# A graph attention kernel: VectorE compares a loaded row of node numbers to make the turned one-hot, in place of TensorE's turning and ScalarE's copies, in two of the three layers

## The chip, the cores and the metric

The kernel runs on one core of a Trainium2 chip. The metric is the device time of one launch in microseconds (us). A core has a matrix engine (TensorE, PE in the profile), a vector engine (VectorE, DVE), an activation engine (ScalarE, ACT), a general engine (GpSimd, POOL) and a queue engine (SyncE, SP). Each works through its own program in order, and they wait for each other by semaphores. PEld is TensorE's loading of weights, which runs beside its matmuls.

## The reference, cut to what matters

```python
# 50000 nodes, 256 features, 8 heads of 32, 75000 edges sorted by dst (each node has one edge to itself)
def _gat_layer(x, W, al, ar, b, src, dst, apply_act):
    h = (x @ W).reshape(N_NODES, HEADS, HEAD_DIM)
    el = jnp.einsum('nhd,hd->nh', h, al)
    er = jnp.einsum('nhd,hd->nh', h, ar)
    e = jax.nn.leaky_relu(el[src] + er[dst], negative_slope=NEG_SLOPE_ATTN)
    m = jax.ops.segment_max(e, dst, num_segments=N_NODES)
    ex = jnp.exp(e - m[dst])
    s = jax.ops.segment_sum(ex, dst, num_segments=N_NODES)
    a = ex / s[dst]
    msg = h[src] * a[:, :, None]
    out = jax.ops.segment_sum(msg, dst, num_segments=N_NODES)
    ...                                   # + b; leaky_relu in all but the last layer

h = relu(layernorm(x));  x = x + three _gat_layers of h      # the change is in the first two
h = relu(layernorm(x));  x = x + dot-product attention over the same edges, by source node
```

## The kernel before, in words

The nodes are laid out in 392 blocks of 128. Seven blocks are a batch, so a layer has 56 batches (`NBATCH`). The stages follow each other: constants and weights; sorting the edges into their blocks, beside the first layer norm and its product with W (tiles named `order_...`, up to about 606 us); graph layer 0 (to about 1475 us); graph layer 1 (to about 2355 us); graph layer 2 with its residual (to about 3150 us); the q, k and v products; the dot-product layer. Layers 0 and 1 are the function `gat_layer`; both have tiles named `gat_...`.

For each block there are up to 128 edges that do not go from a node to itself. `graph.local` holds, for each edge (partition) and block (column), the node of the block that the edge belongs to. From it VectorE makes the one-hot matrix, edges by nodes, for seven blocks at once (`OneHot.make`, L1031). TensorE uses it in two ways:

- `add_up` (L1271) multiplies the one-hot with the gathered and weighted rows, which sums the messages of each node.
- `spread_er` (L1261) needs it turned, nodes by edges, to give each edge the `er` of its node. TensorE turns it by a product with the identity (`OneHot.turn`, L1040, four blocks and then three, through one PSUM bank), and ScalarE copies the bank to `cols` (`OneHot.copy`, L1047).

The work of a block n after that: `weigh` (VectorE L1158, messages times weights), `add_up` (TensorE L1271), `weigh_own` (VectorE L1166), `average` (VectorE L1174), `turn_mean` (TensorE L1280), `shift` (ScalarE L1345), `leak` (VectorE L1181), `multiply` with the next layer's W (TensorE L1289), `finish` (ScalarE L1354, L1355). Each engine's order is written out by hand in its function `batch`: the slot b of a batch on VectorE holds `weigh` of block b+4, `leak` of b+1, `weigh_own` and `average` of b+3; on TensorE it holds `add_up` of b+3, `multiply` of b and `turn_mean` of b+2 (the helper `ahead` does the counting). Between them stand the steps of the edge softmax for the next two batches (class `EdgeSoftmax`: `turn` L952, `turn_back` L996, `invert` L1002, and others), and the one-hot of the batch three ahead, in slot 4 of VectorE. The turning stands in TensorE's slots 0 and 1. `average` and `multiply` of neighbouring blocks share two PSUM banks and two buffers each, so the engines can't drift apart by more than two blocks.

GpSimd gathers the source rows by indirect DMA, one per block, four batches ahead (L1092). SyncE loads the rows of the nodes themselves (`load_own`, L1105) and the `walls` of the softmax (L929), and stores the results (L1111). Batches run in a hardware loop of four batches a turn (`over_batches`); the first batches of a layer are handled by the functions `first`, the last four by code after the loop.

## Time and profile before

| | |
|---|---|
| median of 3 runs | 5248.55 us (5244.57 to 5249.78) |
| the profiled execution | 5240.44 us, with a span of 5238.8 us |
| mean granted TensorE clock | 0.976 of full speed |
| TensorE busy (matmul) | 4876.1 us, 93% of the span |
| VectorE busy | 4676.3 us, 89% |
| ScalarE busy | 2112.3 us, 40% |
| GpSimd busy | 2105.4 us, 40% |
| the 16 DMA engines, mean | 49.9% for SyncE's queue, 15.5% for GpSimd's |

A duration in the profile is that of one instruction from start to end. On VectorE and TensorE instructions overlap at their ends: the next one starts before the last one's end is recorded. So the cost of an instruction on its engine is the distance from its start to the start of the next one (its pitch), which is less than its duration, and a busy share near 100% does not say that there is no wait in between. Where an instruction waits, its start stands later than the pitch of the one before it.

### The profile page before, as it was taken

Reading aid. Unit: us, or ns where it says so; the run is one execution under the profiler, and the core shown is the slowest. Engines: PE = TensorE matmul, PEld = TensorE weight load, DVE = VectorE, ACT = ScalarE, POOL = GpSimd, SP = SyncE. Lnnn points to the kernel's source line nnn. Section 1 sums busy time; section 2 is a strip of 40 time slices with the busy share of each in tenths; the row PEclk is TensorE's granted clock in tenths of the full one; section 3 lists DMA queues with packets and bytes.
Section 4 is the critical chain, followed back from the end, with each engine's and each line's share of the span. In section 5 each row is a group of like instructions: output and inputs, shape, how many; then the busy total and the mean of one; then the engine's idle time right before and its main releaser. Section 6 shows DMA issues by size and latency. Waiting matters only on the chain. (4 is left out here: it accounts for less than half of the span.)

```text
span 5238.8 us, 107088 instructions
## 1 busy us (share of the span) xinstructions
PE 4876.1 (93%) x23802; PEld 3584.3 (68%) x23802; DVE 4676.3 (89%) x14090; ACT 2112.3 (40%) x7228; POOL 2105.4 (40%) x1778
## 2 busy tenths in 40 slices
PE   4999799999989999997899897999999988999998
PEld 3777577777767777775666664555555556888887
DVE  7998699999979999997888886888888878999998
ACT  2565355555545555551111112333333323444443
POOL 0001344444444444426555541122112116777774
PEclk9999899999989999998999998999999998999999
DMA  4666454545445545437777775767677758999997
GB/s 134 204 219 209 132 159 155 161 155 159 147 130 163 157 155 163 154 124 225 239 239 241 239 215 188 230 226 233 223 236 231 228 204 226 248 242 246 241 246 158
DMA packets 928150, 1032.31 MB, mean 197 GB/s; under 512 B 78344, under 2 KB 845184, under 8 KB 928008
## 3 DMA queue, kind: packets, MB, share of 16 engines
q1 hardware_dynamic: 787448, 846.49, 49.9%
q0 software_dynamic: 140560, 184.23, 15.5%
q8 instruction: 52, 0.85, 0.1%
q14 instruction: 90, 0.74, 0.0%
HBM read 691.90 MB, written 469.55 MB: 222 GB/s over the span
## 5 line engine op out<-in xcount | busy, mean ns | idle before, releaser
L1092 POOL DMA_INDIRECT kept_rows<-table,gat_place x784 | 813.7, 1038 | 932.8 <-DVE gat_mean L1174 631.0
L1929 PE MATMUL qkv_product<-w_qkv,qkv_hidden_t 128*128 128x256 f32 (+1 forms) x3136 | 1079.8, 487 | 19.3 <-DVE qkv_rows L1819 18.3
L1289 PE MATMUL gat_p_next<-kept_w_gat,gat_mean_t 128*128 128x280 f32 x3136 | 880.9, 403 | 0.0
L1929 PEld LDWEIGHTS qkv_product<-w_qkv,qkv_hidden_t 128*128 128x128 f32 x3136 | 566.4, 191 | 254.3 <-issue 190.9
L1289 PEld LDWEIGHTS gat_p_next<-kept_w_gat,gat_mean_t 128*128 128x128 f32 x3136 | 577.5, 190 | 151.4 <-DVE gat_mean_t L1181 41.1
L1768 POOL TENSOR_TENSOR kept_rows<-qkv_xin,b_o_row 128x1792 f32<-128x1792 f32 x56 | 224.3, 4006 | 937.1 <-DMA out<-kept_rows 873.6
L1428 POOL DMA_INDIRECT kept_rows<-table,gat_place x392 | 427.0, 1089 | 377.9 <-DVE gat_x_rows L1514 176.0
L1997 POOL DMA_INDIRECT kept_rows<-kv_table,dot_place x392 | 448.4, 1144 | 248.9 <-DVE dot_mean L2105 107.6
L1354 ACT COPY gat_out_rows<-gat_p_next 128x264 f32<-128x264 f32 x784 | 297.4, 379 | 602.4 <-PE gat_p_next L1289 602.4
L1271 PE MATMUL gat_p_sum<-kept_rows,gat_onehot 128*128 128x264 f32 x1568 | 504.3, 404 | 20.5 <-DVE kept_rows L1158 3.1
L1345 ACT ACTIVATE gat_mean_t<-gat_p_mean,kept_b_col 128x128 f32<-128x128 f32 x1568 | 496.0, 372 | 52.1 <-PE gat_p_mean L1280 45.8
L1819 DVE TENSOR_TENSOR qkv_rows<-qkv_product,b_qkv_row 128x256 f32<-128x256 f32 (+1 forms) x784 | 398.8, 550 | 120.4 <-PE qkv_product L1929 117.0
L701 PE MATMUL order_p_product<-kept_w_gat,order_hidden_t 128*128 128x280 f32 x1568 | 438.9, 403 | 0.6 <-ACT order_hidden_t L659 0.6
L1783 ACT COPY qkv_hidden_t<-qkv_turned 128x256 f32<-128x256 f32 x392 | 146.2, 373 | 713.8 <-PE qkv_turned L1919 713.8
L2214 PE MATMUL dot_p_next<-kept_w_o,dot_mean_t 128*128 128x256 f32 x1568 | 403.6, 380 | 1.2 <-ACT dot_out_rows L2283 1.2
L1174 DVE TENSOR_TENSOR gat_mean<-gat_p_sum,kept_rows 128x256 f32<-128x256 f32 x784 | 330.8, 422 | 28.9
L1181 DVE SCALAR_TENSOR_TENSOR gat_mean_t<-gat_mean_t 128x256 f32<-128x256 f32 x784 | 326.6, 417 | 19.1 <-ACT gat_mean_t L1345 3.5
L1597 PE MATMUL gat_p_sum<-kept_rows,gat_onehot 128*128 128x264 f32 x784 | 272.7, 430 | 73.3 <-DVE kept_rows L1500 73.2
L2214 PEld LDWEIGHTS dot_p_next<-kept_w_o,dot_mean_t 128*128 128x128 f32 x1568 | 296.5, 190 | 50.2 <-issue 5.6
L1166 DVE SCALAR_TENSOR_TENSOR kept_rows<-gat_p_sum,kept_rows 128x256 f32<-128x256 f32 x784 | 321.1, 410 | 2.0 <-PE gat_p_sum L1271 2.0
L1047 ACT COPY gat_onehot_t<-gat_p_turn 128x512 f32<-128x512 f32 x336 | 179.1, 533 | 354.9 <-PE gat_p_turn L1040 354.9
L1158 DVE TENSOR_TENSOR kept_rows<-kept_rows,gat_weight 128x256 f32<-128x256 f32 x784 | 317.2, 405 | 0.0
(261 smaller groups left out, 9966.1 us busy)
## 6 DMA issues: line engine op xcount, KB each, us to landing
kept_rows<-table SPq DMA_DIRECT2D x168, 896.0 KB, 5.1
table<-gat_out_rows SPq DMA_DIRECT2D x112, 924.0 KB, 4.3
kv_table<-qkv_rows SPq DMA_DIRECT2D x56, 1792.0 KB, 9.5
table<-order_rows_out SPq DMA_DIRECT2D x56, 924.0 KB, 4.2
q_table<-qkv_rows SPq DMA_DIRECT2D x56, 924.0 KB, 4.3
kept_er<-q_table SPq DMA_DIRECT2D x56, 924.0 KB
x<-gat_x_rows SPq DMA_DIRECT2D x56, 896.0 KB, 5.0
dot_own_v<-kv_table SPq DMA_DIRECT2D x56, 896.0 KB, 9.3
```

The lines of the kernel that those rows point to most:

```text
L701: last = nc.tensor.matmul(p_product[n % 2][:, 0:WCOLS], hidden_t[:, n % RP, c, :], k.w_gat[:, 0, c, :], start=(c == 0), stop=(c == 1))
L1092: pool.indirect_dma_start(rows[:, a.s, b, 0, :], None, table_in, bass.IndirectOffsetOnAxis(place[:, a.s, b:b + 1], 0), bounds_check=N - 1, ...
L1174: dve.tensor_tensor(mean[:, q], p_sum[q][:, 0:F], rows[:, a.s, b, 1, 0:F], ALU.add).then_inc(averaged, 1)
L1181: dve.scalar_tensor_tensor(out=v, in0=v, scalar=SLOPE_ACT, in1=v, op0=ALU.mult, op1=ALU.max).then_inc(activated, 1)
L1271: nc.tensor.matmul(p_sum[q][:, 0:ROW], hot.rows[:, a.s, b, :], rows[:, a.s, b, 0, :], start=True, stop=True).then_inc(summed, 1)
L1289: last = nc.tensor.matmul(p_next[q][:, 0:WCOLS], mean_t[:, ring(a, b), c, :], k.w_gat[:, layer + 1, c, :], start=(c == 0), stop=(c == 1))
L1345: last = nc.scalar.activation(mean_t[:, ring(a, b), c, :], p_mean[:, c * P:(c + 1) * P], ACT.Identity, bias=k.b_col[:, layer, c:c + 1])
L1428: pool.indirect_dma_start(rows[:, a.s, b, 0, :], None, table_in, bass.IndirectOffsetOnAxis(place[:, a.s, b:b + 1], 0), bounds_check=N - 1, ...
L1819: last = dve.tensor_tensor(rows[m][:, a.q, b, 0:cols], product[m][r][:, 0:cols], bias, ALU.add)
L1929: last = nc.tensor.matmul(product[m][out][:, 0:cols], hidden_t[:, r, c, :], w[:, c, :], start=(c == 0), stop=(c == 1))
L1997: pool.indirect_dma_start(rows[:, a.s, b, 0:KV], None, kv_table, bass.IndirectOffsetOnAxis(place[:, a.s, b:b + 1], 0), bounds_check=N - 1, ...
L2214: last = nc.tensor.matmul(p_next[:, 0:F], mean_t[:, ring(a, b), c, :], k.w_o[:, c, :], start=(c == 0), stop=(c == 1))
```

## The change

In `gat_layer` the class `OneHot` is replaced by `ComparedOneHot`. Its `make` is the same. For the turned form a row of the numbers in `local` is stored in device memory while the edges are sorted, as bf16 (`graph.nodes`, one row of 128 edges a block). SyncE loads the seven rows of a batch into all 128 partitions (`load_nodes`, 1792 bytes a partition, two buffers), and VectorE compares them with the partition's own number (`k.node`, one value a partition) in one instruction of 896 elements (`make_turned`). `cols` now holds two batches of seven blocks. The layer 2 and the dot-product layer keep `OneHot`.

```diff
@@ make_constants (POOL)
+            pool.iota(k.node[:], pattern=[[1, 1]], base=0, channel_multiplier=1,
+                      allow_small_or_imprecise_dtypes=True).then_inc(filled, 1)
-            pool.wait_ge(filled, 2)
+            pool.wait_ge(filled, 3)
@@ sort_and_project (POOL stores the rows; DVE makes them in the chain behind L613)
+                pool.dma_start(graph.nodes[0:3 * P, :].rearrange("(i p) c -> p i c", p=P), nodes[:, g, 0:3, :]).then_inc(stored, 16)
+                pool.dma_start(graph.nodes[3 * P:NBK, :], nodes[0:NBK - 3 * P, g, 3, :]).then_inc(stored, 16)
...
             ch.link(dve.tensor_scalar(local, local, float(P), None, ALU.min))
+            ch.link(dve.tensor_copy(nodes[:], local))
@@ new
+class ComparedOneHot:
+    def __init__(self, nc, k, s, graph):
+        self.rows = s.sb("onehot", [P, RG, BATCH, P])
+        self.cols = s.sb("onehot_t", [P, 2, BATCH, P])
+        self.nodes = s.sb("nodes", [P, 2, BATCH * P], BF16)
...
+    def load_nodes(self, sp, a):
+        sp.dma_start(self.nodes[:, a.q, :], self.graph.nodes[bass.ds(a.i * BATCH, BATCH), :].rearrange(
+            "(o b) e -> o (b e)", o=1).to_broadcast([P, BATCH * P])).then_inc(self.loaded[a.q], 16)
+
+    def make_turned(self, dve, a):
+        dve.wait_ge(self.loaded[a.q], (a.pairs + 1) * 16)
+        dve.tensor_scalar(self.cols[:, a.q].rearrange("p b e -> p (b e)"), self.nodes[:, a.q, :], self.k.node[:], None,
+                          ALU.is_equal).then_inc(self.made_t, 1)
@@ gat_layer, SP: first() and batch()
+                for h in range(2):
+                    hot.load_nodes(sp, Batch(0, h))
+                for h in range(2, RG):
+                    sp.wait_ge(hot.made_t, h - 1)
+                    hot.load_nodes(sp, Batch(0, h))
                 for h in range(RG):
                     sp.wait_ge(averaged, (h + 1) * BATCH)
                     load_own(Batch(0, h))
...
                     soft.load_walls(sp, a.plus(RG))
+                    sp.wait_ge(hot.made_t, a.i + 3)
+                    hot.load_nodes(sp, a.plus(RG))
@@ gat_layer, DVE: first() and batch()
+                for h in range(3):
+                    if h == 2:
+                        dve.wait_ge(spread, 2)
+                    hot.make_turned(dve, Batch(0, h))
...
+                    if b == 6 and after >= 3:
+                        dve.wait_ge(spread, (a.i + 2) * 2)
+                        hot.make_turned(dve, a.plus(3))
                     ahead(weigh_own, a, b, 3, after)
@@ gat_layer, PE
             def spread_er(a, g):
-                pe.wait_ge(hot.copied, a.i * 2 + (g + 1))
+                pe.wait_ge(hot.made_t, a.i + 1)
...
-                    if b == 0 and after >= 2:
-                        hot.turn(pe, a.plus(2), 0)
                     if b == 1 and after >= 2:
                         spread_er(a.plus(2), 0)
-                        hot.turn(pe, a.plus(2), 1)
@@ gat_layer, ACT
-                    if b == 0 and after >= 2:
-                        hot.copy(act, a.plus(2), 0)
-                    if b == 1 and after >= 2:
-                        hot.copy(act, a.plus(2), 1)
```

Line numbers move by 8 to 47. On TensorE, slots 0 and 1 of a batch within the loop held this before (`gat_p_turn` is the turning, `gat_p_er` the spreading of `er`, `gat_p_next` the product with W):

```order
L1289 MATMUL gat_p_next<-kept_w_gat,gat_mean_t 128x280 x2
L1037 REGISTER_ALU
L1038 ISA
L1040 MATMUL gat_p_turn<-kept_ident,gat_onehot 128x128 x4
L1276 REGISTER_ALU
L1278 REGISTER_ALU
L1280 MATMUL gat_p_mean<-kept_ident,gat_mean 128x128 x2
...
L1261 MATMUL gat_p_er<-kept_er,gat_onehot_t 128x16
L1040 MATMUL gat_p_turn<-kept_ident,gat_onehot 128x128 x3
L992 ISA
L996 MATMUL gat_p_soft<-kept_ident,gat_powers 128x56 x3
```

and hold this now:

```order
L1336 MATMUL gat_p_next<-kept_w_gat,gat_mean_t 128x280 x2
L1323 REGISTER_ALU
L1325 REGISTER_ALU
L1327 MATMUL gat_p_mean<-kept_ident,gat_mean 128x128 x2
...
L1308 MATMUL gat_p_er<-kept_er,gat_onehot_t 128x16
L1000 ISA
L1004 MATMUL gat_p_soft<-kept_ident,gat_powers 128x56 x3
```

The seven turnings are gone; the transposes of the mean follow the product directly, and those of the softmax follow the spreading.

On VectorE, from slot 6 of a batch into slot 0 of the next, this stood before (`gat_mean_t` is written by `leak`, `kept_rows<-gat_p_sum` by `weigh_own`, `gat_mean` by `average`):

```order
L1158 TENSOR_TENSOR kept_rows<-kept_rows,gat_weight 128x256
L1181 SCALAR_TENSOR_TENSOR gat_mean_t<-gat_mean_t 128x256
L1164 REGISTER_ALU
L1166 SCALAR_TENSOR_TENSOR kept_rows<-gat_p_sum,kept_rows 128x256
L1174 TENSOR_TENSOR gat_mean<-gat_p_sum,kept_rows 128x256
```

and this stands now:

```order
L1198 TENSOR_TENSOR kept_rows<-kept_rows,gat_weight 128x256
L1221 SCALAR_TENSOR_TENSOR gat_mean_t<-gat_mean_t 128x256
L1291 REGISTER_ALU
L1077 ISA
L1078 TENSOR_SCALAR gat_onehot_t<-gat_nodes,kept_node 128x896
L1204 REGISTER_ALU
L1206 SCALAR_TENSOR_TENSOR kept_rows<-gat_p_sum,kept_rows 128x256
L1214 TENSOR_TENSOR gat_mean<-gat_p_sum,kept_rows 128x256
```

The comparison is inserted between `leak` and `weigh_own`, and everything of VectorE behind it moves back by its pitch.

## Rows read from the trace of the kernel before

**Rows 1.** Busy us by engine, 700 to 1400 us: PE, PEld, DVE, ACT, POOL, then PEclk.

```profile
700.00:1400.00 700.00, 692.50 (x3824) 548.87 (x3823) 663.41 (x2029) 395.05 (x1474) 333.88 (x324) 1.00 0.51 158
```

**Rows 2.** One line, 700 to 1400 us: ns min/median/max, first and last start.

```profile
L1031 DVE TENSOR_TENSOR gat_onehot<-kept_iota,kept_local x46: 1076/1082/1084, 705.2 to 1389.0; 128x896 f32<-128x896 f32 x46
```

**Rows 3.** Timeline of VectorE, one batch: start, duration, line, tiles [idle before].

```profile
1009.13 1.08 DVE L1031 TENSOR_TENSOR gat_onehot<-kept_iota,kept_local 128x896 f32<-128x896 f32 x1
...
1011.44 0.40 DVE L1181 SCALAR_TENSOR_TENSOR gat_mean_t<-gat_mean_t 128x256 f32<-128x256 f32 x1
...
1013.21 0.41 DVE L1181 SCALAR_TENSOR_TENSOR gat_mean_t<-gat_mean_t 128x256 f32<-128x256 f32 x1
1013.55 0.41 DVE L1166 SCALAR_TENSOR_TENSOR kept_rows<-gat_p_sum,kept_rows 128x256 f32<-128x256 f32 x1
...
1015.20 0.39 DVE L1181 SCALAR_TENSOR_TENSOR gat_mean_t<-gat_mean_t 128x256 f32<-128x256 f32 x1
...
1017.89 0.42 DVE L1174 TENSOR_TENSOR gat_mean<-gat_p_sum,kept_rows 128x256 f32<-128x256 f32 x1
1018.64 0.51 DVE L1002 RECIPROCAL gat_inverse<-gat_p_soft 128x56 f32<-128x56 f32 x1 [0.32 <-PE gat_p_soft L996]
...
1020.66 0.42 DVE L1174 TENSOR_TENSOR gat_mean<-gat_p_sum,kept_rows 128x256 f32<-128x256 f32 x1
1021.21 0.21 DVE L1142 TENSOR_TENSOR gat_logit<-kept_rows,gat_p_er 128x56 f32<-128x56 f32 x1
...
1023.16 0.41 DVE L1158 TENSOR_TENSOR kept_rows<-kept_rows,gat_weight 128x256 f32<-128x256 f32 x1
1023.64 0.42 DVE L1181 SCALAR_TENSOR_TENSOR gat_mean_t<-gat_mean_t 128x256 f32<-128x256 f32 x1
1024.32 1.08 DVE L1031 TENSOR_TENSOR gat_onehot<-kept_iota,kept_local 128x896 f32<-128x896 f32 x1
```

**Rows 4.** Timeline of ScalarE in the same batch.

```profile
1022.97 0.64 ACT L1345 ACTIVATE gat_mean_t<-gat_p_mean,kept_b_col 128x128 f32<-128x128 f32 x2
```

**Rows 5.** Timeline of TensorE in the same batch (neighbours of a kind merged).

```profile
1011.89 1.21 PE L1289 MATMUL gat_p_next<-kept_w_gat,gat_mean_t 128*128 128x280 f32 x4
...
1014.90 0.60 PE L1040 MATMUL gat_p_turn<-kept_ident,gat_onehot 128*128 128x128 f32 x4
1015.34 0.38 PE L1280 MATMUL gat_p_mean<-kept_ident,gat_mean 128*128 128x128 f32 x2
...
1016.00 1.11 PE L1289 MATMUL gat_p_next<-kept_w_gat,gat_mean_t 128*128 128x280 f32 x4
1016.95 0.96 PE L1261 MATMUL gat_p_er<-kept_er,gat_onehot_t 128*128 x8
1017.76 0.52 PE L1040 MATMUL gat_p_turn<-kept_ident,gat_onehot 128*128 128x128 f32 x3
1018.21 0.39 PE L996 MATMUL gat_p_soft<-kept_ident,gat_powers 56*128 56x56 f32 x3
```

**Rows 6.** VectorE's groups by line and form: count, busy us, mean ns.

```profile
L555 DVE TENSOR_SCALAR order_before<-order_start,order_pair 128x513 bf16<-128x513 f32 x4 | 1.7, 481 | 0.0
L419 DVE TENSOR_SCALAR order_sides<-order_bit 128x896 f32<-128x896 int32 x1 | 0.6, 628 | 0.0
```

**Rows 7.** Timeline of VectorE, where four L555 stand behind each other.

```profile
464.40 1.66 DVE L555 TENSOR_SCALAR order_before<-order_start,order_pair 128x513 bf16<-128x513 f32 x4
```

**Rows 8.** Timeline of VectorE, the batch in which the loop turns.

```profile
1059.56 0.42 DVE L1174 TENSOR_TENSOR gat_mean<-gat_p_sum,kept_rows 128x256 f32<-128x256 f32 x1
1060.12 0.28 DVE L979 TENSOR_TENSOR gat_with_own<-gat_powers 56x128 f32<-56x128 f32 x1
```

**Rows 9.** Timeline of VectorE at the start of layer 0.

```profile
618.20 0.21 DVE L1142 TENSOR_TENSOR gat_logit<-kept_rows,gat_p_er 128x56 f32<-128x56 f32 x1 [9.11 <-DMA kept_rows<-table,gat_place]
```

**Rows 10.** Timeline of GpSimd in the batch of rows 3 and in a later one.

```profile
1018.49 1.00 POOL L1092 DMA_INDIRECT kept_rows<-table,gat_place  x1 [6.11 <-DVE gat_mean L1174]
...
1043.38 1.17 POOL L1092 DMA_INDIRECT kept_rows<-table,gat_place  x1 [0.30 <-issue]
```

More of the change, by code:

```diff
@@ L117, in __init__ @@
         self.iota_f = s.sb("iota", [P, P])
+        self.node = s.sb("node", [P, 1])
         self.ones_b = s.sb("ones_b", [P, P], BF16)
@@ L142, in __init__ @@
         self.edges = dram(f"edges{tag}", (2 * P + 2, P))
+        self.nodes = dram(f"nodes{tag}", (NBK, P), BF16)
 MIDDLE = 196 * P
@@ L227, in sort_and_project @@
         both = s.sb("both", [P, NG, BC, WALL + 1])
+        nodes = s.sb("nodes", [P, NG, BC, P], BF16)
         p_cross = [s.ps(f"p_cross{i}", [P, 512]) for i in range(2)]
@@ L330, in _ @@
                                                 bounds_check=2 * P + 1, oob_is_err=False).then_inc(fetched, 16)
-            for i, n in enumerate((16 * NG * BC * 2, 64, 64)):
+            for i, n in enumerate((16 * NG * BC * 2, 64, 128)):
                 k.pool_count[i] += n
@@ L1048, in copy @@
                             self.p_turn[:, 0:n * P]).then_inc(self.copied, 1)
+class ComparedOneHot:
+    def __init__(self, nc, k, s, graph):
+        self.nc, self.k, self.graph = nc, k, graph
+        self.rows = s.sb("onehot", [P, RG, BATCH, P])
+        self.cols = s.sb("onehot_t", [P, 2, BATCH, P])
+        self.nodes = s.sb("nodes", [P, 2, BATCH * P], BF16)
+        self.made, self.made_t = s.sem("hot"), s.sem("hot_t")
+        self.loaded = [s.sem(f"nodes_loaded{i}") for i in range(2)]
+    make = OneHot.make
+    def load_nodes(self, sp, a):
[5 more added lines that the diff above has]
+                          ALU.is_equal).then_inc(self.made_t, 1)
 def gat_layer(nc, k, graph, table_in, layer, table_out):
@@ L1061, in gat_layer @@
         out_rows = s.sb("out_rows", [P, 2, BATCH, ROW])
-        hot = OneHot(nc, k, s, graph)
+        hot = ComparedOneHot(nc, k, s, graph)
         soft = EdgeSoftmax(nc, k, s, graph, 1.0)
@@ L1257, in spread_er @@
             def spread_er(a, g):
-                pe.wait_ge(hot.copied, a.i * 2 + (g + 1))
+                pe.wait_ge(hot.made_t, a.i + 1)
                 for j in range(G0 if g == 0 else BATCH - G0):
                     b = g * G0 + j
-                    last = nc.tensor.matmul(each_er[:, b, :], hot.cols[:, g, j, :],
+                    last = nc.tensor.matmul(each_er[:, b, :], hot.cols[:, a.q, b, :],
                                             k.er[:, bass.ds((a.i * BATCH + b) * (2 * HEADS), 2 * HEADS)],
@@ L1298, in first @@
                 for g in range(2):
-                    hot.turn(pe, a, g)
                     spread_er(a, g)
-                for g in range(2):
-                    hot.turn(pe, then, g)
                 soft.turn(pe, a)
@@ L1359, in first @@
                 a, then = Batch(0, 0), Batch(0, 1)
-                for g in range(2):
-                    hot.copy(act, a, g)
                 copy_own(a)
-                for g in range(2):
-                    hot.copy(act, then, g)
                 soft.exponentiate(act, a)
@@ L2644, in gnn_kernel @@
         k.er = s.sb("er", [P, NBK * 2 * HEADS])
-        by_dst, by_src = (Graph(s, lambda name, shape: nc.dram_tensor(name, shape, F32, kind="Internal").ap(), g)
+        by_dst, by_src = (Graph(s, lambda name, shape, dt=F32: nc.dram_tensor(name, shape, dt, kind="Internal").ap(), g)
                           for g in range(2))
```

4 lines of the change are left out of this document (2 added, 2 removed).

## The prediction

> **What bounds the kernel now.** I read the busy time by stretch first. Between 700 and 1400 us TensorE is busy for 692.50 of 700 us, VectorE for 663.41, ScalarE for 395.05, at the full clock [rows 1]: two engines look full, but these times hide the overlap at the ends of instructions. So the next view is the distance between equal instructions. The one-hots of 46 batches start from 705.2 to 1389.0, 683.8 / 45 = 15.20 us a batch [rows 2]. Third, the timelines of one batch, on both engines, to see where each waits for the other.
>
> VectorE waits in three places [rows 3]. After the `average` at 1017.89 an instruction could start 0.34 later (the distance from 1013.21 to 1013.55), at 1018.23; L1002 starts at 1018.64, for TensorE's softmax transposes: 0.41 of wait. L1142 could start at 1021.00 and starts at 1021.21: 0.21. The `leak` at 1023.64 could start at 1023.50: 0.14, for ScalarE's `shift` (1022.97 to 1023.61, [rows 4]), which waits for TensorE. That is some 0.7 us of slack a batch. TensorE waits just behind the one-hot: its product at 1011.89 needs the `leak` of 1011.44 to 1011.84, starts 0.05 behind its end, and its four parts take 1.21 where undisturbed ones (1016.00) take 1.11, so a wait costs TensorE another 0.10 to get going [rows 3, 5]. So a batch is one path: VectorE from 1023.64 over the one-hot to slot 6, then TensorE to about 1022.6, then ScalarE, then VectorE again. Both parts count, and what decides is where an instruction is taken out or put in.
>
> **What is taken out.** On TensorE four turnings, 1014.90 to 1015.34 = 0.44, and three, 1017.76 to 1018.21 = 0.45 [rows 5]: 0.89 us a batch, in its part of the path. ScalarE's two copies stand beside these and end nobody's wait at the path's end, where ScalarE works on `finish` and `shift`: 0.
>
> **What is put in: the comparison.** No row has its form. L555 is the nearest: a comparison with one value a partition, between a 2-byte and a 4-byte type, 513 elements, 481 ns [rows 6]; four of them last 1.66 us in all, so the pitch is (1.66 - 0.48) / 3 = 0.39 [rows 7]. L419 has 896 elements without a value a partition, 628 ns [rows 6]. The one-hot has 896 elements too and takes 1081 ns [rows 2]. If L419 runs at twice its rate, the 453 ns between them are half of 896 elements: 0.5 ns an element at the faster rate. By that rate the 383 elements more than L555's are 0.2 us, so the comparison has a pitch of 0.39 + 0.20 = 0.59, say 0.60, and lasts 0.68. The bounds are 0.39 below (L555's pitch, for a shorter row of the same kind) and 1.00 above (the one-hot's 1.08, less the 0.09 by which L555's pitch is under its duration). I take 0.60, since L555 and L419 agree on the rate.
>
> **Where it stands.** Between the `leak` at 1013.21 and the `weigh_own` at 1013.55 [rows 3]. What follows moves by 0.60. The next `leak`, at 1015.20, goes to 1015.80 and ends at 1016.19, and the product of TensorE that needs it starts at 1016.24 in place of 1016.00. The turning that is gone ahead of it (0.44) is thus eaten: TensorE comes there early and waits. With the 0.10 for getting going, the spreading starts at 1017.29 in place of 1016.95 and ends 0.81 later, at 1018.10. Now the second turning is gone too. Of its 0.45, three transposes are 0.33 (four took 0.44), and 0.12 is the change to the softmax transposes (`turn_back`); I take it that most of it (0.09) stays. They then start at 1018.19 in place of 1018.21: -0.02; if nothing of it stays, -0.11. From there TensorE does not wait to the end of its part, so ScalarE's `shift` and VectorE's `leak` at 1023.64 come 0.02 earlier.
> VectorE by itself: L1002 can start at 1018.83, 0.19 later than now, L1142 at 1021.19, the `leak` at 1023.48. Its slack of 0.7 takes the 0.60, with 0.1 left. So the path over TensorE decides, at -0.02 a batch.
> One batch of four is different. Where the loop turns, VectorE loses another 0.22 (1059.56 to 1060.12 is 0.56, in place of 0.34, [rows 8]). Today that lies in the wait for L1002, since the mean over 46 batches is that of a single one (15.20 against 15.19). It stands between the comparison and the `leak` of 1015.20, so now it rides on: +0.20 there. The mean is (3 x -0.02 + 0.20) / 4 = +0.035 us, and for 53 batches in each of two layers +3.7 us.
>
> **The rest.** Waits that come with it: SyncE waits for `made_t` before `load_nodes`; behind it in SyncE's queue stands the store. The count it wants was reached a batch earlier (the comparison is made three batches ahead), so 0. VectorE's waits are for a load issued over a batch earlier and a spreading of the batch before: 0. If a load came late, everything of VectorE would stand behind it. DMA engines are at 0.51 [rows 1], and 0.23 MB more a batch is 8% of what is moved: 0. While sorting, the copy of 1024 elements lies in VectorE's chain: L419's 628 ns and 128 elements more, with its wait 0.8. The new constant takes about 0.2. At the start of a layer the three comparisons (1.8 us) stand in a wait of 9.11 us for the first gather [rows 9]: 0. But the loads of the nodes' own rows now follow the first comparisons, and in layer 0 fall beside the gathers: 0 to 3, I take 1. Sum: 3.7 + 0.8 + 0.2 + 1 = about +6 us. The profiled execution took 5240.44 (span 5238.8), so it would be 5246; the median of the runs is 8 above it, and the forecast goes on the median: 5248.55 + 6 = 5254 us.
>
> **A port that two engines share.** In the batch of rows 3 GpSimd's gather at 1018.49 comes after 6.11 us of idle, from 1012.38 on [rows 10]; the comparison at 1013.55 to 1014.2 falls into it. Counted over both layers, 9 of 104 batches have a gather there, as at 1043.38 [rows 10]. If a gather held the comparison up, the mean of half its 1.00 us in 9 batches would be 4.5 us; if the gathers moved on top of it in every batch, 0.5 x 106 = 53 us. The Trainium skill ("SBUF — State Buffer", on who interferes with whom) says that a one-source VectorE operation in a two-port mode and a GpSimd operation lock each other out for the whole instruction. By that rule the cost would lie between those two; without it the sum stands as above.
>
> **The rivals.**
> 1. *TensorE's relief comes through (faster).* The path over TensorE loses the full change-over (-0.11) and the loop's turn stays hidden. Then VectorE alone limits, 0.7 - 0.6 = -0.1 a batch: -11 us, + 2 = 5240; with a comparison at its lower bound of 0.39 both paths lose another 0.21 x 106 = 22 us: 5218. For it: TensorE is the fuller engine [rows 1]. Against: the turning of slot 0 stands just ahead of a product that VectorE now delays, and no row shows 896 elements at such a pitch.
> 2. *VectorE becomes the bound (slower).* The comparison needs two waits and two register computations by VectorE's sequencer. If these are not hidden behind the `leak`, they cost once more what the loop's turn costs, 0.1 to 0.22 a batch: with 0.15, 16 us, 5270. It decides once comparison and waits together exceed about 0.7, VectorE's slack. For it: VectorE has no slack left. Against: register computations stand between many rows at an even 0.34.
> 3. *The comparison runs at one element a cycle, or on the shared port (slower).* Pitch 1.00, +0.40 a batch: 42 us more, 5297. Against: L555 and L419 both run at two.
> 4. *The comparison waits for its load each time.* Then the change loses whole microseconds a batch: over 5350. The loads of `walls` take the same way and nobody waits for them.
>
> **Chances.** The forecast 0.55, rival 1 0.16 (mostly close to 5238), rival 2 0.18, rival 3 with the port 0.10, rival 4 0.01. A measurement of this kernel can tell about 0.2%, 10.5 us: below 5238 is faster, above 5259 slower. The forecast's own range is 5243 to 5259. Faster 0.15, same 0.56, slower 0.29. Leaving a tenth out on either side gives 5236 to 5284.
>
> **What the profile after would show.** Right: a comparison of 0.68 us with 0.60 to the next start; the distance of one-hots 15.15 to 15.25; a wait or a slow start in TensorE's product ahead of the spreading, where there was none; L1002's idle gone or under 0.1; ScalarE's copies gone with no gain from it. Wrong: a distance of 15.1 or less (TensorE's part weighed more than I gave it), or over 15.3 (the comparison or its waits are dearer), an idle of VectorE for `nodes`, or gathers that start under the comparison.

## The result, and the profile after

The changed kernel takes 5375.38 us (median of four runs), the kernel before 5248.27 us, measured beside it. The ratio is 1.0239, with a 95% interval of 1.0219 to 1.0259; it leaves out one run of 5776.77 us at a lower clock, and the other three lie between 5368.25 and 5381.2 us. The prediction said 5254 us, 5236 to 5284: it missed by 121 us, or by 116 from the median of those three (5369.55). The profiled execution of after took 5381.2 us.

**Where the time lies.** The first and the last one-hot of each layer, and the first and the last product of two rows on VectorE in the qkv stage, cut the span into stages. The last column is a kernel of the experiments below: the change with its two side effects undone.

| us | before | after | side effects undone |
|---|---|---|---|
| to the first one-hot | 606.0 | 608.0 | 607.7 |
| layer 0 | 828.5 | 833.4 | 833.4 |
| layer 1 | 831.3 | 937.2 | 833.0 |
| layer 2 | 752.0 | 753.4 | 750.5 |
| qkv stage | 1119.9 | 1143.9 | 1118.4 |
| all the rest | 1101.1 | 1103.7 | 1100.7 |
| span | 5238.8 | 5379.6 | 5243.7 |

Layers 0 and 1 run the same code on the same sizes, and only layer 1 is 105.9 us longer. The qkv stage, which the change does not touch, is 24.0 us longer.

**The steady batch is as predicted.** VectorE's timeline of a batch of layer 0, after (start, duration, engine, line, tiles), answers to [rows 3]:

```profile
1030.67 1.08 DVE L1039 TENSOR_TENSOR gat_onehot<-kept_iota,kept_local 128x896 f32<-128x896 f32 x1
...
1034.77 0.41 DVE L1221 SCALAR_TENSOR_TENSOR gat_mean_t<-gat_mean_t 128x256 f32<-128x256 f32 x1
1035.10 0.67 DVE L1078 TENSOR_SCALAR gat_onehot_t<-gat_nodes,kept_node 128x896 f32<-128x896 bf16 x1
1035.70 0.41 DVE L1206 SCALAR_TENSOR_TENSOR kept_rows<-gat_p_sum,kept_rows 128x256 f32<-128x256 f32 x1
1036.14 0.42 DVE L1214 TENSOR_TENSOR gat_mean<-gat_p_sum,kept_rows 128x256 f32<-128x256 f32 x1
1036.48 0.27 DVE L987 TENSOR_TENSOR gat_with_own<-gat_powers 56x128 f32<-56x128 f32 x1
...
1037.35 0.39 DVE L1221 SCALAR_TENSOR_TENSOR gat_mean_t<-gat_mean_t 128x256 f32<-128x256 f32 x1
...
1040.05 0.42 DVE L1214 TENSOR_TENSOR gat_mean<-gat_p_sum,kept_rows 128x256 f32<-128x256 f32 x1
1040.39 0.50 DVE L1010 RECIPROCAL gat_inverse<-gat_p_soft 128x56 f32<-128x56 f32 x1
...
1044.70 0.41 DVE L1198 TENSOR_TENSOR kept_rows<-kept_rows,gat_weight 128x256 f32<-128x256 f32 x1
1045.16 0.42 DVE L1221 SCALAR_TENSOR_TENSOR gat_mean_t<-gat_mean_t 128x256 f32<-128x256 f32 x1
...
1045.84 1.08 DVE L1039 TENSOR_TENSOR gat_onehot<-kept_iota,kept_local 128x896 f32<-128x896 f32 x1
```

The comparison lasts 0.67 us and the next instruction starts 0.60 behind it. The batch is 1045.84 - 1030.67 = 15.17 us, against 15.19 before. L1010 starts 0.34 behind L1214, so the wait for TensorE that stood there before (L1002 in [rows 3]) is gone. TensorE in the same batch, answering to [rows 5]:

```profile
1037.80 1.21 PE L1336 MATMUL gat_p_next<-kept_w_gat,gat_mean_t 128*128 128x280 f32 x4
1038.84 0.96 PE L1308 MATMUL gat_p_er<-kept_er,gat_onehot_t 128*128 x8
1039.73 0.39 PE L1004 MATMUL gat_p_soft<-kept_ident,gat_powers 56*128 56x56 f32 x3
```

The product starts 0.06 behind the end of the `leak` it needs (1037.35 + 0.39), takes 1.21 instead of 1.11, the spreading follows after 1.04 and the softmax transposes after 0.89. ScalarE's `shift` closes the path, answering to [rows 4]:

```profile
1044.49 0.64 ACT L1386 ACTIVATE gat_mean_t<-gat_p_mean,kept_b_col 128x128 f32<-128x128 f32 x2
```

It ends at 1045.13, and the `leak` that needs it starts 0.03 later, at 1045.16: 0.46 behind L1198, where 0.34 would do. So VectorE still waits for ScalarE at the end of its batch, for 0.12 us, which is too short for the view to print. From the `leak` at 1037.35 over TensorE and ScalarE to this one it takes 7.81 us, where it took 8.44 before (1015.20 to 1023.64), and the rest of the batch, VectorE's part with the comparison, is longer by the 0.60. This is the path that the prediction gave for the steady batch.

**Where the loop turns.** The same two instructions of VectorE (L1214, then L987), first in layer 0, then in layer 1, both after, answering to [rows 8]:

```profile
1005.58 0.42 DVE L1214 TENSOR_TENSOR gat_mean<-gat_p_sum,kept_rows 128x256 f32<-128x256 f32 x1
1006.14 0.28 DVE L987 TENSOR_TENSOR gat_with_own<-gat_powers 56x128 f32<-56x128 f32 x1
...
1653.26 0.42 DVE L1214 TENSOR_TENSOR gat_mean<-gat_p_sum,kept_rows 128x256 f32<-128x256 f32 x1
1659.65 0.28 DVE L987 TENSOR_TENSOR gat_with_own<-gat_powers 56x128 f32<-56x128 f32 x1 [5.97 <-issue]
```

In layer 0 the distance is 0.56 us (0.34 within the loop's body, so the turn costs 0.22), and that batch takes 15.39. In layer 1 it is 6.39 us. "<-issue" says that VectorE waited for no semaphore that the profile shows. The batches with a turn take 22.3 to 26.8 us there (twelve of them, 104.3 us over 15.4 each); the others stay at 15.16. The waits of VectorE in layer 1, after, 1590 to 2300 us (us in total, times, longest):

```profile
DVE gat_with_own L987 <- issue: 55.3, 10, 6.0
DVE gat_inverse L1010 <- PE gat_p_soft L1004: 17.1, 11, 1.9
DVE gat_logit L1182 <- ACT gat_logit L1377: 10.6, 6, 2.0
DVE gat_mean_t L1221 <- ACT gat_mean_t L1386: 6.5, 10, 1.5
```

So in ten turns 5.5 us each stand in the wait itself and 3.4 us behind it, where VectorE waits for TensorE and ScalarE. Why these are late is seen in the windows around one turn (busy PE, PEld, DVE, ACT, POOL, then PEclk, DMA share, GB/s):

```profile
1650.00:1654.00 4.00, 3.83 (x16) 2.40 (x16) 3.62 (x10) 2.03 (x10) 2.66 (x2) 1.00 0.82 278
1654.00:1660.00 6.00, 0.25 (x2) 0.01 (x1) 0.35 (x2) 0.94 (x4) 0.00 (x0) 0.70 0.41 140
1660.00:1664.00 4.00, 3.68 (x14) 2.92 (x14) 3.50 (x11) 0.45 (x2) 0.17 (x1) 0.60 0.01 2
1664.00:1668.00 4.00, 4.00 (x26) 3.51 (x26) 3.23 (x12) 1.91 (x7) 3.09 (x4) 1.00 0.15 37
```

All engines all but stop with VectorE. The granted clock is 0.70 in the standstill and 0.60 in the 4 us after it, so for part of that time the lower of the two levels (1.2 GHz of 2.4), and a part of a product that takes 399 ns otherwise (L1336) takes up to 675.

**The trace names the suspect.** Part 3 of the page, first before, then after (queue, kind: packets, MB, share of 16 engines):

```profile
q14 instruction: 90, 0.74, 0.0%
```

```profile
q14 instruction: 149, 1.22, 0.1%
```

59 more transfers of 8 KB that carry instructions. By their start times none lies between 680 and 1435 us (layer 0), and in layer 1 five belong to every turn of the loop: 1626.3, 1651.8, 1657.5, 1660.1 and 1667.9 us, then the same again 67.9 us later. The third and the fourth stand around the end of the 5.97 us wait.

### The profile page after: what moved, and what is told of

It reads as the page before. It is cut to its first block and busy times, and to the rows that moved or that the text cites. A ratio compares the mean times of both kernels' runs of the same rounds, so it can differ in the third digit from the quotient of the medians.

```text
span 5379.6 us, 105563 instructions
## 1 busy us (share of the span) xinstructions
PE 4905.4 (91%) x23018; PEld 3534.3 (66%) x23018; DVE 4765.0 (89%) x14203; ACT 2005.7 (37%) x7004; POOL 2225.3 (41%) x1783
## 5 line engine op out<-in xcount | busy, mean ns | idle before, releaser
L1125 POOL DMA_INDIRECT kept_rows<-table,gat_place x784 | 932.1, 1189 | 923.6 <-DVE gat_mean L1214 602.5
L1336 PE MATMUL gat_p_next<-kept_w_gat,gat_mean_t 128*128 128x280 f32 x3136 | 912.0, 414 | 0.0
L1336 PEld LDWEIGHTS gat_p_next<-kept_w_gat,gat_mean_t 128*128 128x128 f32 x3136 | 584.4, 194 | 183.9 <-DVE gat_mean_t L1221 74.0
L1318 PE MATMUL gat_p_sum<-kept_rows,gat_onehot 128*128 128x264 f32 x1568 | 527.9, 419 | 92.3 <-DVE kept_rows L1198 73.6
L1461 POOL DMA_INDIRECT kept_rows<-table,gat_place x392 | 427.2, 1090 | 376.8 <-DVE gat_x_rows L1547 177.7
L1852 DVE TENSOR_TENSOR qkv_rows<-qkv_product,b_qkv_row 128x256 f32<-128x256 f32 (+1 forms) x784 | 398.8, 550 | 104.3 <-PE qkv_product L1962 99.3
L1214 DVE TENSOR_TENSOR gat_mean<-gat_p_sum,kept_rows 128x256 f32<-128x256 f32 x784 | 331.1, 422 | 28.8
L1318 PEld LDWEIGHTS gat_p_sum<-kept_rows,gat_onehot 128*128 128x128 f32 x1568 | 243.0, 195 | 169.4 <-DVE kept_rows L1198 132.7
L1858 DVE TENSOR_TENSOR qkv_own<-qkv_rows 128x256 f32<-128x256 f32 x392 | 330.3, 843 | 13.5
L1630 PE MATMUL gat_p_sum<-kept_rows,gat_onehot 128*128 128x264 f32 x784 | 273.5, 431 | 73.7 <-DVE kept_rows L1533 73.5
L1221 DVE SCALAR_TENSOR_TENSOR gat_mean_t<-gat_mean_t 128x256 f32<-128x256 f32 x784 | 322.9, 412 | 17.8 <-ACT gat_mean_t L1386 10.3
L1327 PE MATMUL gat_p_mean<-kept_ident,gat_mean 128*128 128x128 f32 x1568 | 319.2, 286 | 9.1 <-ACT gat_mean_t L1386 1.6
```

What stands on the lines that cost most here:

```text
L1125: pool.indirect_dma_start(rows[:, a.s, b, 0, :], None, table_in, bass.IndirectOffsetOnAxis(place[:, a.s, b:b + 1], 0), bounds_check=N - 1, ...
L1214: dve.tensor_tensor(mean[:, q], p_sum[q][:, 0:F], rows[:, a.s, b, 1, 0:F], ALU.add).then_inc(averaged, 1)
L1318: nc.tensor.matmul(p_sum[q][:, 0:ROW], hot.rows[:, a.s, b, :], rows[:, a.s, b, 0, :], start=True, stop=True).then_inc(summed, 1)
L1336: last = nc.tensor.matmul(p_next[q][:, 0:WCOLS], mean_t[:, ring(a, b), c, :], k.w_gat[:, layer + 1, c, :], start=(c == 0), stop=(c == 1))
L1461: pool.indirect_dma_start(rows[:, a.s, b, 0, :], None, table_in, bass.IndirectOffsetOnAxis(place[:, a.s, b:b + 1], 0), bounds_check=N - 1, ...
L1852: last = dve.tensor_tensor(rows[m][:, a.q, b, 0:cols], product[m][r][:, 0:cols], bias, ALU.add)
```

## Theories and experiments

**The theory.** VectorE's instructions are fetched in blocks of 8 KB, which is 128 instructions of the compiled program's 64 bytes. A few blocks are held. A loop is repeated without a fetch only if it fits into them; if it does not, the jump back finds its block gone and waits. The change makes the body of the loop 13 instructions longer (300 to 313 in layer 0, 301 to 314 in layer 1, all kinds counted) and moves the start of layer 1's loop by 24. Counted in the compiled programs, the loops of before and layer 0's of after can lie over three blocks while layer 1's of after lies over four, if between 45 and 81 instructions stand ahead of the program in its first block. Rivals: the comparison or its loads wait in layer 1; TensorE's clock falls first.

**1. Move the code, change nothing in the loops.**

```
 over_batches(dve, first, batch)          # VectorE, layer 0
+if layer == 0:
+    for _ in range(74):                  # 41 in the kernel before
+        dve.sem_inc(pad, 1)
```

> The changed kernel, with 74 empty instructions (increments of a semaphore that nobody waits for) on VectorE behind its loop of layer 0, so that everything behind them stands 74 instructions later in its program; nothing in the loops is changed. Theory (instruction fetch): what costs is only where the 314 instructions of layer 1's loop lie over the blocks of 128 instructions (8 KB) that the trace shows being fetched. The places at which the four loops of the two kernels did and did not stall put the end of the stall at a shift of 57 to 91; at 74 the loop lies over three blocks instead of four, its turns take 15.39 us as in layer 0, the whole is 105 us shorter (5255 to 5270 us) and about 60 fetches are gone from the trace. Rival (the comparison or the loads of its nodes wait in layer 1): nothing in them is changed, 5365 to 5385 us, turns of 22 to 27 us. Rival (TensorE's clock falls first and the stall follows): as the changed kernel, 5365 to 5385 us.

Measured: 5272.49 us, ratio to before 1.0047 (1.0031 to 1.0064). Layer 1 takes 834.1 us instead of 937.2, with turns of 15.41, and queue 14 has 89 packets. VectorE's waits from 1590 to 2300 us are down to one line:

```profile
DVE gat_with_own L987 <- issue: 1.7, 11, 0.2
```

Both rivals fall: comparison, loads and products are what they were. The total lies just above the range given, because of the qkv stage (below).

> The kernel before, without any part of the change, with 41 of the same empty instructions on VectorE behind its loop of layer 0. Theory (instruction fetch): layer 1's loop of 301 instructions now lies over four blocks; one batch in four of layer 1 takes 22 to 27 us instead of 15.19, the whole is 85 to 110 us slower (5335 to 5360 us), and about 60 more fetches of 8 KB stand in the trace. Rivals (the comparison, the loads of nodes, contention from them): the kernel has none of these, so 5246 to 5252 us.

Measured: 5304.66 us, ratio 1.0115 (1.0097 to 1.0132). The kernel that holds nothing of the change now stalls in layer 1, with 150 fetches on queue 14:

```profile
DVE gat_with_own L979 <- issue: 36.4, 10, 4.0
DVE gat_inverse L1002 <- PE gat_p_soft L996: 20.0, 38, 2.6
```

Its turns take 18.4 to 25.4 us, and layer 1 62 us more. The mechanism is right, my size was too high: the wait is 3.6 us a turn here against 5.5 in the changed kernel.

**2. Find the edges of the blocks.** The same empty instructions ahead of layer 0's loop and behind it, one run each. B is the number of instructions that stand ahead of the program in its first block.

> The changed kernel with 12 empty instructions on VectorE ahead of layer 0 and 104 behind its loop, one look, to find the place of the block ends. With B the number of instructions that stand ahead of the program's first one in the first block (45 to 80 by the loops seen so far), layer 0's turns stall (over 22 us) only if B is 69 or more, and layer 1's only if B is 57 or more. A stall in layer 0 without one in layer 1 would contradict the theory of blocks.

> The changed kernel with 16 empty instructions ahead of layer 0's loop on VectorE and 96 behind it, one look. The number B of instructions that stand ahead of the program in its first block is 57 to 68 by the runs so far. Layer 0's turns stall only if B is 65 or more, layer 1's only if it is 61 or more; a stall in layer 0 alone would contradict the theory of blocks.

> The changed kernel with 18 empty instructions ahead of layer 0's loop on VectorE and 21 behind it, one look at both ends of the stretch of places that stall. B is 61 to 64 by the runs so far. If it is 63 or 64, layer 0's loop begins at place 71 or 72 of its block, lies over four blocks and stalls, and layer 1's begins at the first or second place of the next block, lies over three and doesn't. If it is 61 or 62, layer 0 doesn't stall and layer 1 does. Exactly one of the two layers stalls, so 5350 to 5385 us; both or neither would contradict the theory of blocks.

Measured: 5363.35, 5374.59 and 5396.64 us. In the first two layer 1 stalls and layer 0 does not, which leaves B at 61 to 65 (the expectations stop at 64, since they count a loop that ends on the last place of the third block as one over four). In the third, layer 0 stalls at each turn (963.2 us instead of 833.4) and layer 1 does not (832.6). VectorE's waits in layer 0, 705 to 1400 us, of that kernel:

```profile
DVE gat_with_own L987 <- issue: 64.7, 10, 6.6
DVE gat_inverse L1010 <- PE gat_p_soft L1004: 18.5, 10, 1.9
```

This run lies 12 us above the range given, as its wait is longer, 6.5 us a turn. Exactly one of the two layers stalled, as expected, and the stall can be moved from one layer to the other by 39 empty instructions.

**3. Lengthen the body, leave its start.** The kernel before with empty instructions inside layer 1's loop, ahead of the last of its four batches, one run each.

> The kernel before, without any of the change, with 16 empty instructions on VectorE inside layer 1's loop (317 instructions in place of 301), one look. With 64 instructions ahead of the program in its first block (what the earlier runs leave), the loop begins at place 66 of its block and ends at place 382 counted from that block's start, inside the third block. Theory of blocks: no stall, one batch in four longer by the 16 empty instructions alone (under 1.5 us), the whole 5246 to 5268 us, 90 to 91 fetches of 8 KB. Rival (any body over about 313 to 314 instructions stalls): turns over 18 us, over 5290 us.

> The same with 24 empty instructions in layer 1's loop (325 instructions): it begins at place 66 and ends at place 390, in the fourth block. Theory of blocks: it stalls at each of its turns, one batch in four takes 18 to 27 us, about 60 more fetches, the whole 5295 to 5370 us. Rival (only the place at which the loop begins decides): no stall, 5246 to 5270 us.

Measured: 5257.54 and 5340.45 us. With 16 one batch in four, the one that holds them, grows by 1.1 us (70 ns each) and there are 89 fetches; with 24 the batch behind the jump back takes 21 us in the median, layer 1 927.5 us, and there are 150 fetches. Both rivals fall: neither length nor start decides alone.

All these loops, with 64 instructions ahead of the program (64 and 65 fit all of them, no other number does). Places count from the start of the block in which the loop begins; the fourth block begins at 384.

| kernel, layer | first | instructions | last | stalls |
|---|---|---|---|---|
| before, 0 and 1 | 49, 66 | 300, 301 | 348, 366 | no |
| after, 0 | 54 | 313 | 366 | no |
| after, 1 | 90 | 314 | 403 | yes |
| after, 74 behind, 1 | 36 | 314 | 349 | no |
| before, 41 behind, 1 | 107 | 301 | 407 | yes |
| after, 12 and 104, 0 / 1 | 66 / 78 | 313 / 314 | 378 / 391 | no / yes |
| after, 16 and 96, 0 / 1 | 70 / 74 | 313 / 314 | 382 / 387 | no / yes |
| after, 18 and 21, 0 / 1 | 72 / 1 | 313 / 314 | 384 / 314 | yes / no |
| before, 16 inside, 1 | 66 | 317 | 382 | no |
| before, 24 inside, 1 | 66 | 325 | 390 | yes |

A last place of 382 does not stall and one of 384 does (383 and 385 with 65 instructions ahead). So VectorE repeats a loop over three blocks without a fetch; over four it fetches five blocks a turn. That fits four blocks held, one of them ahead of the running one; this last is inferred. The Trainium skill ("Runtime: NRT & Kernel Launch", section "Instruction fetch mechanics") says that a taken branch to a target outside the blocks held forces a fetch before execution goes on: by that rule the trace agrees, with 5.97 us of "<-issue". It speaks of two blocks of 16 KB; the fetches of 8 KB and the table above decide here for four of 8 KB.

**4. The qkv stage: where the tiles lie.** It is longer in all kernels with the change and not in the kernel before with 41 empty instructions. The new constant `k.node` takes 32 bytes a partition and stands ahead of nearly every other tile, so all of them lie 32 bytes higher.

```
 self.iota_f = s.sb("iota", [P, P])
+self.spare = s.sb("spare", [P, 1])       # before: 1, 32 or 128 columns, unused
+self.node = s.sb("node", [P, 1])         # after: 1, 16 or 128 columns
```

> The kernel before with one unused tile of 32 bytes a partition at the place among the constants where the change puts its column of node numbers, so that every tile behind it lies 32 bytes higher, as in the changed kernel; no instruction is added or removed. It is about the 15 to 27 us that the qkv stage (end of layer 2 to the start of the dot layer) is longer in all three runs of the changed kernel, while it was unchanged in the kernel before with 41 empty instructions. Theory A (addresses): the shift of 32 bytes does it, 5262 to 5275 us, with VectorE's product of two rows of that stage at 820 to 850 ns on average instead of 742. Theory B (it comes with what runs ahead: the moment at which GpSimd's sums of 4 us meet VectorE's products): 5244 to 5252 us.

> The changed kernel with the 74 empty instructions as before, and its column of node numbers 64 bytes wide in place of 32, so that every tile behind it lies at a multiple of 64 bytes again where it did in the kernel before. Theory A (addresses): 5250 to 5256 us, which is what the prediction gave. Theory B (moment at which the two engines meet): as with the 74 instructions alone, 5265 to 5276 us.

> The kernel before with an unused tile of 512 bytes a partition among its constants, in place of the 32 bytes of the earlier run; no instruction is changed. Theory A2 (the qkv stage is slowed by where its tiles lie within 128 to 512 bytes): 5243 to 5252 us, the qkv stage 1118 to 1120 us from VectorE's first product of two rows to its last. Theory B (any difference sets the moment at which GpSimd's sums meet VectorE's products, and before happens to lie well): 5256 to 5272 us or anything between, the stage 1130 to 1145 us.

> The changed kernel with the 74 empty instructions and with its column of node numbers 512 bytes wide, so that all tiles behind it keep their place within 512 bytes. Theory A2: 5249 to 5257 us, the qkv stage 1118 to 1120 us. Theory B: 5256 to 5276 us, the stage 1130 to 1145 us.

> The kernel before with an unused tile of 128 bytes a partition among its constants, one look. 32 and 64 bytes cost some 15 to 20 us in the qkv stage (1133 to 1144 us in place of 1119), 512 bytes nothing (1118 to 1121 us). If places count within 128 bytes, the stage takes 1118 to 1121 us; if they count within 512 bytes, 1133 to 1144 us.

| shift | kernel | us | ratio to before | qkv stage |
|---|---|---|---|---|
| 32 bytes | before | 5264.06 | 1.0037 (1.0022 to 1.0051) | 1139.3 |
| 64 | after, 74 behind | 5270.64 | 1.0050 (1.0033 to 1.0067) | 1135.2 |
| 128 | before, one run | 5270.25 | | 1143.3 |
| 512 | before | 5246.15 | 0.9998 (0.9988 to 1.0007) | 1120.7 |
| 512 | after, 74 behind | 5249.70 | 1.0009 (0.9999 to 1.0018) | 1118.4 |

An unused tile of 32 bytes costs 19 us (12 to 27), in a kernel where no instruction is different. That is theory A's range. Alignment to 64 bytes, my first reading, is refuted (5270.64 is in theory B's range), and the later ranges by 512 bytes held: shifts of 32, 64 and 128 cost, 512 does not. The last row is the main result: with both side effects undone, the change costs +3 us, which this measurement cannot tell from nothing.

Why does the place matter? The groups of VectorE's product of two rows and of GpSimd's sum in the qkv stage, in the kernel before with the 32 bytes (xcount | busy us, mean ns | idle before):

```profile
L1826 DVE TENSOR_TENSOR qkv_own<-qkv_rows 128x256 f32<-128x256 f32 x392 | 324.1, 827 | 13.6
L1769 POOL TENSOR_TENSOR kept_rows<-qkv_xin,b_o_row 128x1792 f32<-128x1792 f32 x56 | 224.3, 4006 | 957.1 <-DMA out<-kept_rows 893.2 <-DMA qkv_xin<-x 63.9
```

and the product in the kernel before:

```profile
L1825 DVE TENSOR_TENSOR qkv_own<-qkv_rows 128x256 f32<-128x256 f32 x392 | 289.5, 739 | 13.6
```

GpSimd's sum takes the 4006 ns it takes in the kernel before; only VectorE's product is longer, 827 ns against 739, and that only on average: the shortest takes 424 ns in both kernels, the longest 4228, and 54 of the 392 take over 1 us in both. What differs is how long these 54 last: 24 of them under 2 us and 21 over 3.4 before, 10 and 37 with the 32 bytes. The same kernel's timeline shows one meeting of the two:

```profile
3943.66 3.98 POOL L1769 TENSOR_TENSOR kept_rows<-qkv_xin,b_o_row 128x1792 f32<-128x1792 f32 x1 [19.27 <-DMA out<-kept_rows]
...
3944.26 3.67 DVE L1826 TENSOR_TENSOR qkv_own<-qkv_rows 128x256 f32<-128x256 f32 x1
```

The product, 0.42 us when alone, lasts 3.67 us and ends 0.29 behind the end of GpSimd's sum (3943.66 + 3.98). So VectorE loses what is left of the sum when its product comes. Counted over the stage (durations less 0.425 us each), that is 123 us in the kernel before, 158 us with the 32 bytes and 157 us with the change and 74 empty instructions. The Trainium skill ("SBUF — State Buffer", section "SBUF: two separate sides") says that a VectorE operation with two inputs in SBUF and a GpSimd operation that reads SBUF exclude each other for the whole instruction; the trace agrees, with 3.67 us.

**5. Take the long sum away.** If only the moment of the meeting depends on the place, seven short sums must make the stage independent of it.

```
-pool.tensor_tensor(x_rows[:, a.q], xin[:, a.s], more.unsqueeze(1)..., ALU.add).then_inc(added, 1)
+for b in range(BATCH):
+    last = pool.tensor_tensor(x_rows[:, a.q, b], xin[:, a.s, b, :], more, ALU.add)
+last.then_inc(added, 1)
```

> The kernel before with GpSimd's sum of the qkv stage (128x1792, 4.0 us, one a batch) made as seven sums of 128x256. Theory M (it is the length of that operation that holds up VectorE): VectorE's product of two rows falls from 739 to under 560 ns on average, TensorE's wait for VectorE of 18 us there goes, the whole 5222 to 5242 us. Theory N (the place of the tiles slows an operation itself): nothing gained, 5244 to 5255 us.

> The changed kernel with both side effects undone (74 empty instructions behind layer 0's loop, the node column 512 bytes wide) and with GpSimd's sum of the qkv stage made as seven short ones. Theory M: 3 us over before_split, 5225 to 5245 us, which would be ahead of the kernel before. Theory N: 5246 to 5258 us.

> As the run before it, but with the node column 32 bytes wide, as the change has it. Theory M: within 4 us of the run before it, since seven short sums leave nothing for the moment to decide. Theory N: 15 to 20 us slower than it.

Measured: 5220.41 us (ratio 0.9947, 0.9930 to 0.9964), 5225.01 us (0.9955, 0.9938 to 0.9971) and 5224.82 us (0.9957, 0.9940 to 0.9973). Theory M holds; the first time is 2 us below its range. The qkv stage takes 1094.6 us in all three. The shifted one's groups:

```profile
L1970 PE MATMUL qkv_product<-w_qkv,qkv_hidden_t 128*128 128x256 f32 (+1 forms) x3136 | 1077.3, 487 | 0.0
L1866 DVE TENSOR_TENSOR qkv_own<-qkv_rows 128x256 f32<-128x256 f32 x392 | 183.4, 468 | 13.6
```

TensorE no longer waits for VectorE (0.0 us; it was 18.3 us before and 33.9 us with the 32 bytes). The place has no effect on the stage any more (the product's mean still differs, 468 ns here and 492 with the column 512 bytes wide, but nobody waits for it). With the 54 meetings counted above this shows that the place acts through the moment of the meeting and slows no operation itself. How 32 bytes shift that moment (GpSimd's sum is released by the store of `out`) is not settled.

**6. What bounds the steady batch now, and can it be lower?** The comparison on 128 of its 896 columns, in one run. This kernel leaves out six blocks of seven of the turned one-hot, so what it computes is wrong:

```
-hot.make_turned(dve, a.plus(3))
+hot.make_turned(dve, a.plus(3), P)
```

> The changed kernel with the 74 empty instructions, whose comparison in the loop takes only 128 of its 896 columns (six of seven blocks of the turned one-hot are left as the first two batches made them). It measures what the comparison's width costs when nothing hides it. Theory (VectorE bounds the steady batch since the change): the place of the comparison on VectorE falls from 0.60 to about 0.15 us, the batch from 15.16 to 14.72, the whole by about 45 us, to 5222 to 5235 us. Rival (TensorE or the gathers bound it too): the batch falls by less than 0.2 us, the whole stays over 5250 us.

Measured: 5233.23 us. The comparison's duration falls from 670 to 314 ns and its distance to the next start from 0.60 to 0.20:

```profile
1038.97 0.31 DVE L1078 TENSOR_SCALAR gat_onehot_t<-gat_nodes,kept_node 128x128 f32<-128x128 bf16 x1
1039.17 0.41 DVE L1207 SCALAR_TENSOR_TENSOR kept_rows<-gat_p_sum,kept_rows 128x256 f32<-128x256 f32 x1
```

The batch falls from 15.16 to 14.76, by the same 0.40. This number fits the theory, but it does not show that VectorE alone bounds the batch: the comparison also stands in VectorE's part of the path over TensorE and ScalarE, which must fall by the same 0.40. The traces speak for the path. In both kernels the last `leak` of the batch starts 0.46 behind the instruction before it, and 0.03 behind the end of ScalarE's `shift` (0.031 to 0.033 us in each of 40 batches of layer 0); L1182 starts 0.50 behind L1214, and 0.03 behind ScalarE's copy of the spread `er`; and the stretch from `leak` to `leak` over TensorE takes 7.81 us in both. VectorE thus keeps waits of 0.12 and 0.16 us, and the path of the prediction still sets the time. No run takes something out of TensorE's part alone, so how far TensorE could be relieved with a gain is not shown.

> The changed kernel with the comparison on GpSimd in place of VectorE, behind the gathers of the next batch; no empty instructions, since VectorE's loops of 301 and 302 instructions then lie over three blocks. It asks whether a version can beat both kernels. If GpSimd's comparison (1 to 2 us by its sum of 4.0 us over twice the columns with two inputs) runs beside VectorE without holding it up, the steady batch falls by the 0.60 us of VectorE's comparison to 14.6 us, and the whole to 5195 to 5230 us. If it holds up VectorE's products of two tiles as the sums of the qkv stage do (up to 3.7 us each there), the batch is 15.2 to 16.5 us and the whole 5260 to 5400 us.

```
-    if b == 6 and after >= 3:                    # VectorE
-        hot.make_turned(dve, a.plus(3))
+gather(Batch(turn, h).plus(1))                   # GpSimd
+hot.make_turned(pool, Batch(turn, h))
```

Measured: 5357.7 us, ratio 1.0209 (1.0192 to 1.0226). Most batches take 15.0 or 16.1 us, 16.4 where the loop turns, a few up to 17.8. GpSimd's comparison takes 2.55 us, and VectorE's `leak`, with both inputs in SBUF, is at most 1978 ns long where it was at most 427 (ns min/median/max):

```profile
L1236 DVE SCALAR_TENSOR_TENSOR gat_mean_t<-gat_mean_t x307: 387/417/1978, 704.7 to 1387.7; 128x256 f32<-128x256 f32 x154
```

Between 705 and 1400 us the `leak`s that are longer than their median of 417 ns lose 29 us so. That is the same lock as in the qkv stage, in the bad direction. It is not the whole loss: the third and fourth one-hot of each layer are 56 to 57 us apart, some 16 more than with the comparison on VectorE, and the qkv stage is 18.6 us longer than before, as in the other kernels with a column of 32 bytes.

## Why the prediction missed, point by point

- *Comparison at 0.60 between starts, 0.68 long:* 0.60 and 0.67. Right.
- *Three batches in four at -0.02:* 15.16 against 15.19, -0.03, with TensorE's product late and L1010's idle gone, as said. Right.
- *The batch with the loop's turn at +0.20:* 15.39 against 15.19. Right. Over 52 batches a layer the two make 1.4 us, in both layers 2.8.
- *Rest of a layer's start, +1 us:* too small. In layer 0 the third and the fourth one-hot are 40.15 us apart against 36.33 (38.94 to 40.21 in the kernels with the comparison on VectorE, 36.33 to 37.86 in those without); in layer 1 they hardly differ (39.80 against 39.34). The step that put the first comparisons into the 9.11 us of [rows 9] at 0 missed a wait: at the starts comparisons wait for their loads, 10.1 us in three instances over both layers, and in layer 0 the wait for the gather shrinks only from 9.1 to 7.0 us for it.
- *A gather beside the comparison in 9 of 104 batches:* wrong count (from [rows 10]). VectorE and the gathers shifted against each other, and 99 of 112 comparisons have one. It cost nothing: from the fourth comparison of layer 0 on they take 668 to 674 ns. The gather gives way, 1.66 us in the median where it takes 1.00, and nobody waits for it. So the two engines do hold each other up, as the prediction's part on the port feared, but the one held up is the gather, and the cost was neither 4.5 nor 53 us but none:

```profile
1034.23 1.66 POOL L1125 DMA_INDIRECT kept_rows<-table,gat_place  x1 [0.30 <-issue]
```

- *Rival 1 and 3:* not seen. *Rival 2:* not seen either. VectorE lost most of its waits but keeps 0.28 us of them, a little more than the 0.1 that the prediction left it, and the path over TensorE decides. *Rival 4:* at the starts only.
- *The sum, +6 us:* with both side effects undone +3 us was measured, 0.9999 to 1.0018 as a ratio. The sum was sound for what it summed, with some luck in how near it came: the steady batches cost 2.8 us in place of 3.7 and layer 0's start some 3 in place of 1, and in the stages that the change does not touch two executions differ by up to 3 us. One reading in the sum was off: the added 0.23 MB are nearly 10% of what a batch moves (158 GB/s over 15.2 us is 2.4 MB), not 8%; the loads cost nothing in the steady batch all the same.

The step that failed is "The rest". It put each added instruction and the new constant at their time (0.6 us a comparison, 0.2 us for the constant) and what they do to the place of all else at nothing, without a reason: the longer program moved a loop over one block more (some 105 us, 103 of them gone when the code is moved), and a column of 32 bytes moved the tiles so that GpSimd's sum and VectorE's product of a later stage meet for longer (some 20 us). None of the rivals held either, and the range ended 91 us below the median. The trace of before held the hints: the fetch queue's row in part 3 of the page, and 4.0 us sums of GpSimd beside products of 0.74 us on average that are 0.42 us when alone.

What is not settled: why the wait at the turn is 3.6 us in one kernel, 5.5 in another and 6.5 in a third; how many blocks are held ahead of the running one; and how a shift of 32 to 128 bytes changes the moment at which GpSimd's sum starts.

## What to carry to other kernels

Count a loop's instructions on each engine and look at where they lie, in both programs, before believing a sum of durations; if a wait ends on "issue" where a loop turns and the instruction queue has more packets than before, move the code by some empty instructions and see whether the wait goes. Before a change is judged by a few tenths of a per cent, its side effects on place (code and tiles) have to be neutralised in a control. One long GpSimd operation on SBUF beside VectorE operations with two inputs in SBUF is better cut into short ones: here it gave 28 us although GpSimd was busy for longer (282.6 us in place of 224.3), the only gain of the study, with the kernel before (5220.41 us) ahead of the change (5225.01 us).

## What of the hardware was not expected

- VectorE repeats a loop over three blocks of 128 instructions without a fetch and waits 3.3 to 6.6 us at every turn of one over four; 384 against 382 as the last place makes 130 us in a layer.
- Such a standstill costs half as much again behind it: 3.4 us a turn on top of 5.5, with the granted clock at 0.60 to 0.70 in the 10 us around it.
- A comparison of 896 two-byte values with one value a partition takes 670 ns on VectorE, 0.52 ns an element by the 0.40 us that 768 of them make, and 2.55 us on GpSimd.
- 32 bytes of unused SBUF cost 19 us in this kernel, because they shift the moment at which operations of GpSimd and VectorE meet.
- When VectorE's comparison meets a gather of GpSimd, the gather takes 1.66 us in place of 1.00 and the comparison its 0.67 as ever.
